# Expert choices of batches 2 and 3 spread over more slots, and their gate matrices turned one place later

## The chip, the core and the metric

The kernel runs on one core of a Trainium2 chip. A core has five engines that take their instructions in order and wait for one another by semaphores: TensorE (PE: matrix products and transposes), VectorE (DVE), ScalarE (ACT), GpSimd (POOL) and SyncE (SP, which here only issues transfers). The metric is the time of one execution on the device in microseconds; a lower time is better.

## The reference

The input is x, four batches of 750 rows of 64. Three stages follow each other for each batch:

```python
h = _L0_tok_ref(x, W_qry, W_key, v, b)            # additive attention over windows of 9 rows -> 742 rows
h = h + _L0_attn_ref(_layernorm(h), ...)          # one head, 742 x 742 scores, bias by distance
h = h + _L0_ffn_ref(_layernorm(h), gate_w, gate_b, W1, b1, W2, b2)
# the last one, for E = 8 experts:
probs = jax.nn.softmax(xf @ gate_w + gate_b)
top2_vals, top2_idx = jax.lax.top_k(probs, 2)
cw = zeros((N, 8)).at[arange(N)[:, None], top2_idx].add(top2_vals)
out = sum over e of cw[:, e, None] * (gelu(xf @ W1[e] + b1[e]) @ W2[e] + b2[e])
```

Every expert is computed for every row, and the gate matrix cw (zero but for the two best experts of a row) weighs the results.

## The kernel before, in words

The 742 rows of a batch lie in 6 tiles of 126, and a batch is worked in two halves of 378 and 364 columns. Everything is in float32. The program is written by hand for each engine; nothing is moved by a scheduler. First comes the window attention, then attention over 24 tiles (n = 0 to 23), and last the expert stage, in slots k = 0 to 73. Slot k of the expert stage is written `S0 + k` with S0 = 24, or `x(k)` in the tables.

**TensorE in the expert stage.** Slot k (below 64) issues `up(k)`, expert k % 8 on half k // 8 (L1397). Every fourth slot, 7, 11, 15 and so on, issues four `down` products (L1405), of slots k - 7 to k - 4. These four are called down group G0 (slot 7), G1 (slot 11), and so on to G15 (slot 67); G2 is in slot 15, G3 in 19, G5 in 27, G6 in 31, G7 in 35, G9 in 43, G10 in 47, G12 in 55. In the trace each product is two matmul instructions, so a group is x8. In slots 19, 23, 31, 39, ... follows `y_rows` (L1415), which turns a finished half. ScalarE computes one GELU for each up (L1067).

**VectorE in the expert stage.** `gated(p)` (L869), called gating p here, adds the bias to the results of downs 2p and 2p + 1 and multiplies them by the gates; it stands in slot 7 + 2p. The products go to two PSUM banks in turn, so down group Gj may start only after gating 2j - 2, and its second half only after gating 2j - 1. GpSimd adds the experts of a half up (`gather`, L469), after each gating but the first of a half. `y_down` (L884, L886) adds a turned half to the residual.

**The steps between.** The second normalisation, the gate logits and the choice of experts of batch b are cut into small steps, and four tables say in which slot which engine does them. On VectorE a batch has 37 steps, run by `post(b, step)`: 0 to 2 moments of the attention's output, 3 to 9 moments of the sum (L731, L580 to L590), 10 to 15 the six normalised tiles (L744), and 16 to 36 the choice of experts (L773 to L818), of which the last, L818, writes `cws`. The choice is a chain: nearly each step reads what the one before wrote. In a slot the steps of two batches alternate, and they stand ahead of that slot's gating. On TensorE, part 0 and 1 of a batch turn the normalised tiles (L1340), part 2 makes the logits (L1348), part 3 turns `cws` into rows of gates (L1353). They all use PSUM bank 7, so each waits until the one before it in the program was read. On ScalarE part 0 and 1 copy the turned tiles (L1029), part 2 is the exponential or tanh (L1036), part 3 copies the turned gates to `frow` (L1040). GpSimd has two parts, with a power (L454, L460) and broadcasts over 384 columns (L455 to L457).

**The gates' way.** When ScalarE has written `frow`, SyncE writes it to DRAM (`gate_rows<-frow`), and loads it back in eight transfers, each row of gates spread over 64 partitions (L343, into gb for batches 0 and 2, into qk for 1 and 3). Gating 16 is the first that needs batch 2's gates, gating 24 the first that needs batch 3's.

A table is read by `by_slot` (TensorE, ScalarE: one slot for each part, in order) or `in_turns` (VectorE: one slot for each step).

Of the kernel before, what the change touches and what calls it, by code (L numbers as in the profile page):

```python
# [50 lines left out]
def by_slot(*batches):  # L51

    slots = {}
    for b, parts in enumerate(batches):
        for part, slot in enumerate(parts):
            slots.setdefault(slot, []).append((b, part))
    return slots
# [11 lines left out]
def audio_tower(nc, xrow, xcol, w_qry, w_key, tok_v, tok_b, ln1_g, ln1_b, qkv_w, qkv_b, rtable, scale,  # L69
# [5 lines left out]
    with ExitStack() as ctx:  # L75
# [155 lines left out]
        def x(*slots):  # L231

            return tuple(S0 + n for n in slots)

        PE_POST = by_slot((15, 15.5, 16, 22), (22.5, 23) + x(3, 15.5), x(11, 11.5, 15, 27), x(27.5, 31, 31.5, 43.5))

        ACT_POST = by_slot((15, 16, 18, 22), (22, 23) + x(3, 16), x(11, 12, 17, 26), x(28, 32, 34, 44))

        DVE_POST = in_turns((10,) * 3 + (12,) * 7 + (14,) * 6 + (17,) * 4 + (18,) * 3 + (19,) * 3 + (20,) * 7 + (21,) * 4,
                            (15,) * 3 + (19,) * 3 + (20,) * 4 + (21,) * 6 + x(0) * 3 + x(2) * 7 + x(4) * 4 + x(6) * 3
                            + x(10) * 2 + x(12) * 2,
                            (22,) * 3 + x(2) * 7 + x(6) * 4 + x(8) * 2 + x(14) * 4 + x(16) * 4 + x(18) * 4 + x(20) * 2
                            + x(22) * 3 + x(24) * 4,
                            x(10) + x(12) * 2 + x(18) + x(20) * 2 + x(22) * 4 + x(26) * 4 + x(28) * 2 + x(34) * 5
                            + x(36) * 4 + x(38) * 4 + x(40) * 4 + x(42) * 4)

        POOL_POST = by_slot((9, 12), (15, 20), (22,) + x(2), x(13, 23))

# [652 lines left out]
        def _(act):  # L903
# [63 lines left out]
            def half_high(u):  # L967

                b, kind, h = 2 + u // 6, u % 6 // 2, u % 2
                c = slice(HALF * h, HALF * h + HALF)  # L970
                if kind == 2:
                    return
                act.wait_ge(half_mm, u + 1)
                if kind == 0:
                    ins = nc.scalar.activation(hS[:, b - 2, c], ps[:, 7, 0:HALF], ACT.Copy)
                if kind == 1:
                    ins = nc.scalar.activation(kS[:, b, c], ps[:, 7, 0:HALF], ACT.Identity, bias=qkc[:, 1:2])
                ins.then_inc(half_h, 1)
# [40 lines left out]
            def sums_out(g):  # L1019
                act.wait_ge(pv_mm, g + 1)  # L1020
                at_least(act, o_mm, g)
                nc.scalar.activation(oT[:, :], ps[:, 4 if g == NG - 1 else 6, 0:GT * P], ACT.Copy).then_inc(oT_ev, 1)

            def post(b, part):

                if part < 2:
                    h = part
                    act.wait_ge(n3T_mm, 2 * b + h + 1)
                    nc.scalar.activation(nS[:, b, HALF * h:HALF * h + HALF], ps[:, 7, 0:HALF],  # L1029
                                         ACT.Copy).then_inc(nS_ev, 1)  # L1030
                if part == 2:
                    act.wait_ge(lg_shift, b + 1)
                    if b < GELU:
                        nc.scalar.activation(pt[:, 1, :, :], pt[:, 0, :, :], ACT.Exp).then_inc(lg_exp, 1)
                    else:
                        nc.scalar.activation(pt[:, 1, :, :], pt[:, 0, :, :], ACT.Tanh, scale=0.25).then_inc(lg_exp, 1)  # L1036
                if part == 3:
                    act.wait_ge(cwT_mm, b + 1)
                    at_least(act, gate_out, 16 * b)
                    nc.scalar.activation(frow[0:E * NT, 0:P], ps[0:E * NT, 7, 0:P], ACT.Copy).then_inc(cw_h, 1)  # L1040
# [3 lines left out]
            for n in range(B * NT):  # L1044
# [7 lines left out]
                for u in HALVES.get(n, ()):  # L1052
                    half_high(u)
                for b, part in ACT_POST.get(n, ()):
                    post(b, part)
# [3 lines left out]
            for k in range(KC):  # L1059
                if k == 4:  # L1060
                    sums_out(NG - 1)
                for b, part in ACT_POST.get(S0 + k, ()):
                    post(b, part)
# [10 lines left out]
        def _(pe):  # L1074
# [157 lines left out]
            def half_step(u):  # L1232

                b, kind, h = 2 + u // 6, u % 6 // 2, u % 2
                if u == 0:
                    pe.wait_ge(q_out, 2)
                if u > 0:
                    pe.wait_ge(*((half_h, high_copies(u - 1)) if (u - 1) % 6 < 4 else (half_l, low_copies(u - 1))))
                if kind == 0:
                    pe.wait_ge(n1_pool, b)  # L1240
                    for i in range(3):
                        ins = tp(ps[:, 7, P * i:P * i + P],
                                 n1[:, b % 2, 3 * h + i, :, :].rearrange("p d c -> p (d c)"), ident[0:P, 0:P])
                else:
                    rows = slice(C * h, C * h + C)
                    ins = mm(ps[:, 7, 0:HALF], wqk[rows, 2 - kind, :, :].rearrange("p d c -> p (d c)"),  # L1246
                             hS[rows, b - 2, HALF * h:HALF * h + HALF], start=True, stop=True)
                ins.then_inc(half_mm, 1)
# [80 lines left out]
            def post(b, step):  # L1329

                if not last_post:
                    pe.wait_ge(half_l, low_copies(11))
                if last_post:
                    c, s = last_post[-1]
                    pe.wait_ge(*((nS_ev, 2 * c + s + 1), (nS_ev, 2 * c + s + 1), (lg_read, c + 1), (cw_h, c + 1))[s])
                last_post.append((b, step))
                if step < 2:
                    pe.wait_ge(n3_done, 2 * b + step + 1)
                    for i in range(3):
                        ins = tp(ps[:, 7, P * i:P * i + P],  # L1340
                                 n3[b][:, 3 * step + i, :, :].rearrange("p d c -> p (d c)"), ident[0:P, 0:P])
                    ins.then_inc(n3T_mm, 1)
                elif step == 2:
                    pe.wait_ge(nS_ev, 2 * b + 2)
                    if b == 0:
                        pe.wait_ge(ffnw_in, FFNW)
                    for i in range(NT):
                        ins = mm(ps[0:P, 7, E * i:E * i + E], nS[0:C, b, P * i:P * i + P], gatew[0:C, :], start=True,  # L1348
                                 stop=True)
                    ins.then_inc(lg_mm, 1)  # L1350
                else:
                    pe.wait_ge(cw_done, b + 1)
                    tp(ps[0:TALL, 7, 0:P], cws[:, :], ident[0:P, 0:P]).then_inc(cwT_mm, 1)  # L1353
# [5 lines left out]
            for n in range(B * NT):  # L1359
# [14 lines left out]
                for u in HALVES.get(n, ())[-1:]:  # L1374
                    if n % GT:
                        half_step(u)
                for b, step in PE_POST.get(n - 0.5, ()):
                    post(b, step)
# [6 lines left out]
                for u in HALVES.get(n, ())[-1:]:  # L1385
                    if n % GT == 0:
                        half_step(u)
                for b, step in PE_POST.get(n, ()):
                    post(b, step)


            def up(k):
                n, e = k // E, k % E
                b, hf = n // 2, n % 2
                rows, w = slice(C * (e % 2), C * (e % 2) + C), WIDE[hf]
                at_least(pe, gelu_done, k - 3)
                mm(ps[:, k % 4, 0:w], w1s[rows, e, :], nS[rows, b, HALF * hf:HALF * hf + w], start=True,  # L1397
                   stop=True).then_inc(up_mm, 1)
# [86 lines left out]
```

## Time and profile before

| | us |
|---|---|
| median of 3 runs | 187.61 (187.22 to 187.71) |
| the profiled execution, its own time | 187.74 |
| its span in the trace | 186.0 |
| TensorE busy | 171.6 |
| VectorE busy | 130.1 |
| ScalarE busy | 111.7 |
| GpSimd busy | 60.7 |

The span is what the engines' records cover; 1.7 us of the execution's time lie around it. A shorter span is a shorter time by the same amount. The share of busy time is a mean over stages: in the expert stage the engines take turns in being the one that is waited for, so it is read as a timeline, engine by engine.

### The profile page before, as it was taken

To read this page: it belongs to the slowest core of one execution; us is meant where nothing else is said; L and a number is where in the kernel's file an instruction comes from. 1 tells how busy PE (TensorE), PEld (TensorE's weight loads), DVE (VectorE), ACT (ScalarE), POOL (GpSimd) and SP (SyncE) were. 2 spreads that over 40 slices of the span, in tenths; PEclk is the share of its full clock that TensorE was granted. 3 is DMA by queue.
4 is the path that set the end of the run, shared out by engine and by line. 5 is a ranking of instruction groups with operands and counts; after the bars stand their busy time and mean duration, and the time that the engine had idled before them with its cause. 6 is when DMAs were issued, how large, how long until landed. Compare 5 with 4: busy or idle time off the path is not lost.

```text
span 186.0 us, 3698 instructions
## 1 busy us (share of the span) xinstructions
PE 171.6 (92%) x1252; PEld 97.1 (52%) x1252; DVE 130.1 (70%) x406; ACT 111.7 (60%) x231; POOL 60.7 (33%) x82
## 2 busy tenths in 40 slices
PE   5998899879997999999999898999979899989994
PEld 5654349347874554547455644643624364343443
DVE  4289697768657667565795598189899967963660
ACT  0378659246536779677586857876554546647540
POOL 4000000400700615964308003733673642344320
PEclk9999999999999999999999999999999999999998
DMA  4317139700000000000000000490029187018701
GB/s 111 90 18 159 19 17 214 91 0 4 2 0 4 0 0 4 0 7 0 0 0 4 0 2 4 110 229 1 4 69 239 35 224 156 0 39 231 157 18 23
DMA packets 17299, 10.61 MB, mean 57 GB/s; under 512 B 11650, under 2 KB 16898, under 8 KB 17280
## 3 DMA queue, kind: packets, MB, share of 16 engines
q1 hardware_dynamic: 16672, 10.31, 25.1%
q8 instruction: 10, 0.16, 0.4%
q10 hardware_dynamic: 608, 0.06, 0.2%
q14 instruction: 9, 0.07, 0.1%
HBM read 9.51 MB, written 0.86 MB: 56 GB/s over the span
## 4 chain that ended last, share of the span: by engine, by line
PE 73%; DVE 15%; issue 6%; ACT 4%; POOL 0%; DVEq 0%; POOLq 0%
PE ps L1314 9%; PE ps L1397 9%; PE ps L1286 8%; PE ps L1405 7%; PE ps L1118 5%; PE ps L1300 5%; PE ps L1083 3%; PE ps L1170 3%; PE ps L1348 3%; PE ps L1246 3%; PE ps L1173 2%; PE ps L1229 2%; PE ps L1252 2%; PE ps L1340 2%; PE ps L1324 2%
## 5 line engine op out<-in xcount | busy, mean ns | idle before, releaser
L1067 ACT ACTIVATE ts<-ps,b1s 128x378 f32<-128x378 f32 (+1 forms) x64 | 31.8, 570 | 17.9 <-PE ps L1397 17.9
L690 DVE CUSTOM_DVE_ANT_0 ts<-ps,hankel 126x742 f32<-126x742 f32 x24 | 22.3, 930 | 14.2 <-PE ps L1286 13.4
L1006 ACT ACTIVATE xT<-ts,nmax 126x742 f32<-126x742 f32 x24 | 21.9, 913 | 12.5 <-DVE nmax L690 12.5
L1405 PE MATMUL ps<-ts,w2s 128*64 128x378 f32 (+1 forms) x128 | 24.2, 489 | 1.6 <-DVE kbuf L869 1.3
L400 POOL TENSOR_TENSOR ln<-ln,half_neg 126x6 f32<-126x6 f32 x4 | 5.9, 1479 | 59.0 <-DVE ln L590 59.0
L1397 PE MATMUL ps<-nS,w1s 64*128 64x378 f32 (+1 forms) x128 | 24.5, 497 | 0.0
L1015 ACT ACTIVATE pT<-ps 126x384 f32<-126x384 f32 (+1 forms) x48 | 20.5, 480 | 4.7 <-PE ps L1300 4.3
L1286 PE MATMUL ps<-kS,qk 64*126 64x372 f32 x96 | 22.3, 503 | 0.4 <-DVE qk L651 0.4
L1314 PE MATMUL ps<-pT,vals 126*64 126x378 f32 x96 | 18.6, 496 | 0.5 <-issue 0.3
L1300 PEld LDWEIGHTS ps<-ident,xT 62*126 62x126 f32 (+1 forms) x288 | 12.4, 138 | 10.2 <-issue 8.3
L1300 PE MATMUL ps<-ident,xT 62*126 62x62 f32 (+1 forms) x288 | 15.9, 231 | 1.2 <-ACT pT L1015 1.2
L371 DVE TENSOR_TENSOR ts<-qbuf,kbuf 128x765 f32<-128x765 f32 x18 | 16.0, 951 | 1.0 <-ACT kbuf L920 1.0
L1397 PEld LDWEIGHTS ps<-nS,w1s 64*128 64x128 f32 x128 | 11.4, 185 | 8.1 <-ACT ts L1067 2.3
L469 POOL TENSOR_TENSOR ts<-ts 128x378 f32<-128x378 f32 x12 | 10.8, 900 | 13.9 <-DVE ts L869 13.6
L1405 PEld LDWEIGHTS ps<-ts,w2s 128*64 128x64 f32 x128 | 7.5, 135 | 14.0 <-issue 8.6
L932 ACT ACTIVATE ts<-ts 128x765 f32<-128x765 f32 (+1 forms) x14 | 13.5, 1013 | 1.9 <-DVE ts L371 1.9
L1118 PE MATMUL ps<-ts,v 128*64 128x378 f32 x72 | 12.6, 489 | 0.8 <-ACT ts L932 0.7
L469 POOL TENSOR_TENSOR kbuf<-kbuf 128x364 f32<-128x364 f32 x9 | 7.8, 870 | 12.0 <-DVE kbuf L869 11.9
L460 POOL TENSOR_TENSOR ln<-ln,half_neg 126x6 f32<-126x6 f32 x4 | 5.3, 1331 | 16.2 <-DVE ln L590 16.2
L1314 PEld LDWEIGHTS ps<-pT,vals 126*64 126x64 f32 x96 | 5.6, 135 | 9.4 <-issue 7.5
L1286 PEld LDWEIGHTS ps<-kS,qk 64*126 64x126 f32 x96 | 8.8, 187 | 1.7 <-issue 0.7
L454 POOL TENSOR_TENSOR ln<-ln,half_neg 126x6 f32<-126x6 f32 x4 | 5.3, 1332 | 13.2 <-DVE ln L725 13.2
(174 smaller groups left out, 304.8 us busy)
## 6 DMA issues: line engine op xcount, KB each, us to landing
gb<-gate_rows SPq DMA_DIRECT2D x16, 189.0 KB, 4.2
qk<-gate_rows SPq DMA_DIRECT2D x16, 189.0 KB, 4.0
xT<-in_x_columns SPq DMA_DIRECT2D x2, 375.0 KB, 3.6
hankel<-table_ext SPq DMA_DIRECT2D x1, 675.3 KB
xr<-in_x SPq DMA_DIRECT2D x4, 157.5 KB
w1s<-in_L_ffn_W SPq DMA_DIRECT2D x2, 256.0 KB
out<-h SPq DMA_DIRECT2D x3, 157.5 KB
w2s<-in_L_ffn_W SPq DMA_DIRECT2D x1, 256.0 KB
```

The source lines that it names most:

```text
L371: return eng.tensor_tensor(ts[:, k % TS, r, :].rearrange("p (g i) -> p g i", i=WIN), q, key.to_broadcast([128, GROUPS, WIN]), ALU.add)
L469: ins = nc.gpsimd.tensor_tensor(yg[n % 2][:, 0, c], yg[n % 2][:, 0, c], yg[n % 2][:, q, c], ALU.add)
L690: nc.vector.tensor_tensor_reduce(out=sc[:, i % 2, :].rearrange("p (h m) -> p h m", h=2), in0=s, in1=bias, scale=-1.0, scalar=BIG, op0=ALU. ...
L1006: nc.scalar.activation(pr[:, i % 2, 0:NW], sc[:, i % 2, :], ACT.Exp, bias=nmax[:, i % 2:i % 2 + 1], scale=-1.0, accum_out=rsum[:, i:i + 1] ...
L1015: nc.scalar.activation(pT[:, g % 2, :, t, q], ps[0:P, 4 + h, 0:NT * w].rearrange("p (m n) -> p m n", n=w), ACT.Copy).then_inc(pT_ev, 1)
L1067: nc.scalar.activation(ge[:, k % RG, 0:w], ps[:, k % 4, 0:w], ACT.Gelu, bias=b1s[:, k % E:k % E + 1]).then_inc(gelu_done, 1)
L1118: ins = mm(ps[C * h:C * h + C, 2 * j, 0:HALF], v9[:, res, :], ts[:, k % TS, r, c0:c0 + HALF], start=res == 0, stop=res == WIN - 1)
L1286: ins = mm(ps[0:P, 2 * (i % 2) + h, 0:MH + 1], qS[b][rows, P * i:P * i + P], kS[rows, b, (MH - 1) * h:(MH - 1) * h + MH + 1], start=True, ...
L1300: ins = tp(ps[0:P, 4 + h, w * m:w * m + w], pr[q, i % 2, P * m:P * m + P], ident[q, q])
L1314: ins = mm(ps[side:side + C, bank, 0:GT * P], vals[:, b, m, :], pT[:, g % 2, m, :, :].rearrange("p t n -> p (t n)"), start=(m < 2), stop=( ...
L1397: mm(ps[:, k % 4, 0:w], w1s[rows, e, :], nS[rows, b, HALF * hf:HALF * hf + w], start=True, stop=True).then_inc(up_mm, 1)
L1405: mm(ps[side:side + C, 4 + k // 2 % 2, 0:w], w2s[:, k % E, :], ge[:, k % RG, 0:w], start=True, stop=True).then_inc(down_mm, 1)
```

## The change

Three tables change, and no instruction is added or taken away. On TensorE, turning the gates (part 3) of batch 2 goes from slot 27 to slot 31, and that of batch 3 from slot 43.5 (behind the downs of slot 43) to slot 47 (ahead of its downs). On ScalarE the copies follow, from 26 to 30 and from 44 to 46, and the tanh of batch 2 from 17 to 18. On VectorE the choice of batch 2 goes from 4, 4, 4, 2, 3, 4 steps in slots 14 to 24 to 2, 3, 2, 3, 4, 3, 2, 2 steps in slots 14 to 28; that of batch 3 from 5, 4, 4, 4, 4 in slots 34 to 42 to 3, 4, 4, 4, 3, 3 in slots 34 to 44. One of batch 3's normalised tiles goes from slot 26 to slot 28.

```diff
-        PE_POST = by_slot((15, 15.5, 16, 22), (22.5, 23) + x(3, 15.5), x(11, 11.5, 15, 27), x(27.5, 31, 31.5, 43.5))
+        PE_POST = by_slot((15, 15.5, 16, 22), (22.5, 23) + x(3, 15.5), x(11, 11.5, 15, 31), x(27.5, 31, 31.5, 47))
...
-                            (22,) * 3 + x(2) * 7 + x(6) * 4 + x(8) * 2 + x(14) * 4 + x(16) * 4 + x(18) * 4 + x(20) * 2
-                            + x(22) * 3 + x(24) * 4,
```

VectorE, from the logits of batch 2 (slot 14) to gating 6. kbuf<-ps is a gating, pt and pm hold the choice of experts. Before:

```order
L773 TENSOR_TENSOR pt<-ps,gateb 126x48
L777 TENSOR_REDUCE pm<-pt 126x6
L779 TENSOR_TENSOR pt<-pt,pm 126x48
L782 SCALAR_TENSOR_TENSOR pt<-pt,rank 126x48
L869 SCALAR_TENSOR_TENSOR kbuf<-ps,b2c,gb 128x364
L785 TENSOR_REDUCE pm<-pt 126x6
L787 TENSOR_TENSOR pt<-pt,pm 126x48
L789 SCALAR_TENSOR_TENSOR pt<-pt 126x48
L791 TENSOR_REDUCE pm<-pt 126x6
L869 SCALAR_TENSOR_TENSOR kbuf<-ps,b2c,gb 128x364
```

The same place in the changed kernel:

```order
L773 TENSOR_TENSOR pt<-ps,gateb 126x48
L777 TENSOR_REDUCE pm<-pt 126x6
L869 SCALAR_TENSOR_TENSOR kbuf<-ps,b2c,gb 128x364
L779 TENSOR_TENSOR pt<-pt,pm 126x48
L782 SCALAR_TENSOR_TENSOR pt<-pt,rank 126x48
L785 TENSOR_REDUCE pm<-pt 126x6
L869 SCALAR_TENSOR_TENSOR kbuf<-ps,b2c,gb 128x364
L787 TENSOR_TENSOR pt<-pt,pm 126x48
L731 BN_STATS st<-xr 126x6 x2
L789 SCALAR_TENSOR_TENSOR pt<-pt 126x48
L869 SCALAR_TENSOR_TENSOR kbuf<-ps,b2c,gb 128x364
```

Gating 4 now has two steps of the choice ahead of it instead of four; three steps instead of four stand between gating 4 and gating 5, and the steps taken out come later, some of them behind pairs of moments (L731).

TensorE, slots 24 to 31 (row L1353 turns the gates of batch 2, the L1340 rows turn the normalised tiles of batch 3). Before:

```order
L1397 MATMUL ps<-nS,w1s 128x364 x4
L1353 MATMUL ps<-ident,cws 72x126
L1405 MATMUL ps<-ts,w2s 64x378 x4
L1340 MATMUL ps<-ident,n 128x126 x3
L1397 MATMUL ps<-nS,w1s 128x364 x4
L1340 MATMUL ps<-ident,n 128x126 x3
L1405 MATMUL ps<-ts,w2s 64x364 x4
```

And in the changed kernel:

```order
L1397 MATMUL ps<-nS,w1s 128x364 x4
L1405 MATMUL ps<-ts,w2s 64x378 x4
L1340 MATMUL ps<-ident,n 128x126 x3
L1397 MATMUL ps<-nS,w1s 128x364 x4
L1353 MATMUL ps<-ident,cws 72x126
L1340 MATMUL ps<-ident,n 128x126 x3
L1405 MATMUL ps<-ts,w2s 64x364 x4
```

The turning of batch 2's gates stood ahead of G5; it now stands ahead of G6, right before the second turning of tiles, which uses the same bank.

VectorE, from gating 17 to gating 19, where the choice of batch 3 ends. Before (h<- rows are y_down):

```order
L869 SCALAR_TENSOR_TENSOR ts<-ps,b2c,gb 128x378
L884 TENSOR_TENSOR h<-ps,xr 126x192
L886 TENSOR_TENSOR h<-ps,h 126x192
L811 TENSOR_REDUCE pm<-pt 126x6
L813 RECIPROCAL pm<-pm 126x6
L815 TENSOR_TENSOR pt<-pt,pm 126x48
L818 TENSOR_TENSOR cws<-pt 126x6x8
L869 SCALAR_TENSOR_TENSOR ts<-ps,b2c,gb 128x378 x2
```

And in the changed kernel:

```order
L869 SCALAR_TENSOR_TENSOR ts<-ps,b2c,gb 128x378
L884 TENSOR_TENSOR h<-ps,xr 126x192
L886 TENSOR_TENSOR h<-ps,h 126x192
L806 SCALAR_TENSOR_TENSOR pt<-pt 126x48
L808 TENSOR_TENSOR pt<-pt 126x48
L811 TENSOR_REDUCE pm<-pt 126x6
L869 SCALAR_TENSOR_TENSOR ts<-ps,b2c,gb 128x378
L813 RECIPROCAL pm<-pm 126x6
L815 TENSOR_TENSOR pt<-pt,pm 126x48
L818 TENSOR_TENSOR cws<-pt 126x6x8
L869 SCALAR_TENSOR_TENSOR ts<-ps,b2c,gb 128x378
```

The chain's last step L818 stood ahead of gating 18 and now stands behind it, and two more steps stand behind y_down.

## Rows read from the trace of the kernel before

**Rows 1.** Busy us by stretch: PE, PEld, DVE, ACT, POOL, then clock, DMA, GB/s.

```profile
135.00:140.00 5.00, 3.65 (x21) 1.49 (x23) 4.83 (x14) 2.36 (x6) 3.39 (x4) 1.00 0.38 87
```

**Rows 2.** Timeline, PE: start, duration, engine, line, tiles [wait before, who ended it].

```profile
133.27 1.44 PE L1405 MATMUL ps<-ts,w2s 128*64 128x364 f32 x8
...
138.59 0.83 PE L1405 MATMUL ps<-ts,w2s 128*64 128x364 f32 x4 [1.29 <-DVE kbuf L869]
...
145.66 0.27 PE L1353 MATMUL ps<-ident,cws 126*72 126x126 f32 x1 [0.49 <-DVE cws L818]
...
147.68 0.51 PE L1340 MATMUL ps<-ident,n 126*128 126x126 f32 x3 [0.32 <-DVE n L744]
...
150.08 1.44 PE L1405 MATMUL ps<-ts,w2s 128*64 128x364 f32 x8
...
154.72 1.44 PE L1405 MATMUL ps<-ts,w2s 128*64 128x364 f32 x8
...
157.56 1.75 PE L1405 MATMUL ps<-ts,w2s 128*64 128x378 f32 x8
...
163.29 0.27 PE L1353 MATMUL ps<-ident,cws 126*72 126x126 f32 x1 [0.63 <-DVE cws L818]
...
164.91 1.44 PE L1405 MATMUL ps<-ts,w2s 128*64 128x364 f32 x8
...
171.08 1.49 PE L1405 MATMUL ps<-ts,w2s 128*64 128x378 f32 x8
```

**Rows 3.** Timeline, DVE, same columns.

```profile
133.99 0.75 DVE L779 TENSOR_TENSOR pt<-pt,pm 126x48 f32<-126x48 f32 x1
134.86 0.96 DVE L782 SCALAR_TENSOR_TENSOR pt<-pt,rank 126x48 f32<-126x48 f32 x1
135.74 0.58 DVE L869 SCALAR_TENSOR_TENSOR kbuf<-ps,b2c,gb 128x364 f32<-128x364 f32 x1
...
137.86 0.59 DVE L869 SCALAR_TENSOR_TENSOR kbuf<-ps,b2c,gb 128x364 f32<-128x364 f32 x1
...
141.66 0.57 DVE L869 SCALAR_TENSOR_TENSOR kbuf<-ps,b2c,gb 128x364 f32<-128x364 f32 x1
...
156.14 0.20 DVE L787 TENSOR_TENSOR pt<-pt,pm 126x48 f32<-126x48 f32 x1
156.37 0.95 DVE L789 SCALAR_TENSOR_TENSOR pt<-pt 126x48 f32<-126x48 f32 x1
...
157.72 0.59 DVE L869 SCALAR_TENSOR_TENSOR kbuf<-ps,b2c,qk 128x364 f32<-128x364 f32 x1
...
162.90 0.24 DVE L818 TENSOR_TENSOR cws<-pt 126x48 f32<-126x48 f32 x1
...
172.01 1.25 DVE L869 SCALAR_TENSOR_TENSOR ts<-ps,b2c,qk 128x378 f32<-128x378 f32 x2 [1.66 <-PE ps L1405]
```

**Rows 4.** Timeline, POOL, same columns.

```profile
134.76 0.99 POOL L456 TENSOR_TENSOR qbuf<-qbuf,g2b 126x384 f32<-126x384 f32 x1
135.83 1.00 POOL L457 TENSOR_TENSOR xr<-qbuf,h 126x384 f32<-126x384 f32 x1
136.78 0.86 POOL L469 TENSOR_TENSOR ts<-ts 128x378 f32<-128x378 f32 x1
...
156.30 0.95 POOL L469 TENSOR_TENSOR kbuf<-kbuf 128x364 f32<-128x364 f32 x1 [3.20 <-DVE kbuf L869]
```

**Rows 5.** Timeline, ACT, same columns: two GELUs, and the copy of batch 3's gates.

```profile
155.25 1.04 ACT L1067 ACTIVATE ts<-ps,b1s 128x378 f32<-128x378 f32 x2
...
163.60 0.27 ACT L1040 ACTIVATE frow<-ps 48x126 f32<-48x126 f32 x1 [1.01 <-PE ps L1353]
```

**Rows 6.** Timeline of SyncE's queue: batch 3's gates out, then back in.

```profile
163.89 0.31 SPq L333 DMA_DIRECT2D gate_rows<-frow  x1
165.40 5.55 SPq L343 DMA_DIRECT2D qk<-gate_rows  x8
```

**Rows 7.** The page, part 6: a gate load, KB, median us from issue to landing.

```profile
qk<-gate_rows SPq DMA_DIRECT2D x16, 189.0 KB, 4.0
```

More of the change, by code:

```diff
@@ L233, in x @@
             return tuple(S0 + n for n in slots)
-        PE_POST = by_slot((15, 15.5, 16, 22), (22.5, 23) + x(3, 15.5), x(11, 11.5, 15, 27), x(27.5, 31, 31.5, 43.5))
-        ACT_POST = by_slot((15, 16, 18, 22), (22, 23) + x(3, 16), x(11, 12, 17, 26), x(28, 32, 34, 44))
+        PE_POST = by_slot((15, 15.5, 16, 22), (22.5, 23) + x(3, 15.5), x(11, 11.5, 15, 31), x(27.5, 31, 31.5, 47))
+        ACT_POST = by_slot((15, 16, 18, 22), (22, 23) + x(3, 16), x(11, 12, 18, 30), x(28, 32, 34, 46))
         DVE_POST = in_turns((10,) * 3 + (12,) * 7 + (14,) * 6 + (17,) * 4 + (18,) * 3 + (19,) * 3 + (20,) * 7 + (21,) * 4,
@@ L243, in audio_tower @@
                             + x(10) * 2 + x(12) * 2,
-                            (22,) * 3 + x(2) * 7 + x(6) * 4 + x(8) * 2 + x(14) * 4 + x(16) * 4 + x(18) * 4 + x(20) * 2
-                            + x(22) * 3 + x(24) * 4,
-                            x(10) + x(12) * 2 + x(18) + x(20) * 2 + x(22) * 4 + x(26) * 4 + x(28) * 2 + x(34) * 5
-                            + x(36) * 4 + x(38) * 4 + x(40) * 4 + x(42) * 4)
+                            (22,) * 3 + x(2) * 7 + x(6) * 4 + x(8) * 2 + x(14) * 2 + x(16) * 3 + x(18) * 2 + x(20) * 3 + x(22) * 4
+                            + x(24) * 3 + x(26) * 2 + x(28) * 2,
+                            x(10) + x(12) * 2 + x(18) + x(20) * 2 + x(22) * 4 + x(26) * 3 + x(28) * 3 + x(34) * 3
+                            + x(36) * 4 + x(38) * 4 + x(40) * 4 + x(42) * 3 + x(44) * 3)
         POOL_POST = by_slot((9, 12), (15, 20), (22,) + x(2), x(13, 23))
```

## The prediction

> **What bounds the kernel now.** I first read the busy time by stretch. From 135 to 140 us TensorE is busy 3.65 us of 5 and VectorE 4.83, the others at most 3.39 [rows 1]: here the matrix engine waits for VectorE. The timeline of TensorE then gives the waits one by one [rows 2]. In the expert stage they are: 1.29 us ahead of the second half of G3, for gating 5; 0.49 us ahead of the turning of batch 2's gates, for L818; 0.32 us ahead of the turning of batch 3's tiles, for L744; some 0.3 us inside G8 (1.75 us, where G12 takes 1.49); and 0.63 us ahead of the turning of batch 3's gates, again for L818. That is 3.0 us in all. From G10 at 164.91 us on I found no wait in TensorE's timeline, and the last product ends the kernel. So whatever G10 gains or loses is what the kernel gains or loses, as long as no new wait arises behind it, and I work out G10's new start.
>
> Third, the timelines of VectorE and GpSimd side by side. A step of the choice lasts 0.20 us when undisturbed, and the next, which reads it, starts 0.23 us after it (156.14, 156.37). But L779, L782 and L789 last 0.75, 0.96 and 0.95 us [rows 3]. Each of the last two ends 0.07 us after a GpSimd operation does: L782 at 135.82 against L456 at 135.75, L789 at 157.32 against the gather at 157.25 [rows 3, 4]. So a step of two SBUF inputs is held while GpSimd works, whatever its own size. A gating, which reads PSUM, lasts 0.57 to 0.59 us whether GpSimd works or not. And L787 at 156.14, 0.16 us ahead of the gather at 156.30, was not held: the first step behind a gating gets in before that gating's gather, the second does not.
>
> The Trainium skill says why (SBUF — State Buffer, Who interferes with whom): a VectorE instruction with two SBUF inputs shares a read interface with GpSimd, and whoever issues first has it for the whole instruction. The holds above agree with it.
>
> **The change, part by part.** No instruction is added. Each stage below is worked out from the start of the one before.
>
> 1. Gatings 4 and 5. Before, gating 4 stood behind L779 and L782, both held, and started at 135.74. Now only two steps stand ahead of it, done before 133.99 [rows 3], and it waits for its two downs. A gating that waits for its downs starts 0.93 us after the group does (171.08, 172.01) [rows 2, 3], so gating 4 starts at 133.27 + 0.91 to 0.93 = 134.18. A gating's record is 0.59 long and the next one's begins 0.08 before its end (135.82 against 135.74), so L779 comes up at 134.69. L456 starts on GpSimd at 134.76 [rows 4]. **Here the forecast forks.** If L779 gets in (A), only L782 is held, until 135.82, L785 follows, and gating 5 starts at 135.97. If L779 is held until 135.82, L782 is held by L457 until 136.83 + 0.07 = 136.90 (B), and gating 5 starts at 137.05. Before it started at 137.86 [rows 3]. L779 is 0.07 us ahead of L456; the nearest rows are one that got in at 0.16 ahead and one that was held at 0.07 behind (156.14 and 156.37 against 156.30). 0.07 ahead lies nearer to the first, so I take A, with little confidence. By the Trainium skill's rule above, that the first to issue has it, the sum would be A's (186.87); by the held case it would be B's (187.94).
>
> The first half of G3 ends at 137.30 (138.59 less 1.29), so its second half starts there or a little earlier (A), or at 137.78 (B), instead of 138.59.
>
> 2. Up to gating 7. GpSimd still works on L457 and a gather until 137.64 [rows 4] and then on the gathers of gatings 5 and 6, taken at 0.83 each (0.86 and 0.95 in rows 4, the longer one where a step had got in), and these hold L789, L793 and L795 in turn. Adding them up, A: gating 6 at 137.63, behind L789; L793 held to 138.6, L795 to 139.5, gating 7 at 139.45. B: 138.55, 140.2, and 140.52. Before: 141.66 [rows 3]. So gating 7 gains 2.2 us or 1.1 us, but five steps of the choice (L785 to L804) that stood ahead of it have gone behind.
>
> 3. From gating 7 to the turning of batch 3's tiles. Before, 147.68 - 141.66 = 6.02 us [rows 2, 3]. Now nine steps of the choice lie between instead of seven, two more at 0.24 each; alternating with moments and tiles hides some 0.2 of it. 6.3 us, so the turning is at 145.78 (A) or 146.85 (B). TensorE has done G4 and G5 by then (G5 ends near 144.8 or 145.85) and stands 1.0 us: the wait that G5 had for L818 is gone, and one for L744 is there in its place.
>
> 4. From that turning to G6. Before, 150.08 - 147.68 = 2.40 us [rows 2]. Now the turning of batch 2's gates stands between (0.27), and behind it the second turning of tiles has to wait until ScalarE has copied the gates out of bank 7. ScalarE copies them behind two GELUs of that up group: the first of these starts 0.91 us after the ups (taken as for a gating after its downs), two take 1.04 less a tail of 0.11, the copy 0.27 [rows 5]. So the turning is released 0.47 (a turning of 0.51 less its tail) + 0.91 + 0.93 + 0.27 + 0.07 for the semaphore = 2.65 us after the first one, and G6 comes 0.47 later, at 3.12. This costs 0.72. G6 starts at 148.90 (A) or 149.97 (B) instead of 150.08.
>
> 5. G6 to G7: the same work, 154.72 - 150.08 = 4.64 us. G7 starts at 153.54 or 154.61.
>
> 6. From G7 to G10, 10.19 us before. Gating 14 starts 0.91 after G7. Behind it stand L782 (gets in), L785, L787 and L789 instead of L787 to L793; L787 is held by the gather, which starts 0.68 us after a gating does (0.16 after the step behind it, rows 3 and 4) and lasts 0.95, so gating 15 starts at G7 + 2.7, where it was at 157.72 - 154.72 = 3.0 [rows 2, 3]. The 0.3 us inside G8 goes. From gating 15 to the end of L818 (162.90 + 0.24) it was 163.14 - 157.72 = 5.42 us. Now two more steps (L791, L793) stand there: 0.48; gating 18 too: 0.51; and three steps are held, L793 by 0.6, L806 by 0.2 and L815 by 0.65, where one was held by 0.4: 1.1 more (estimates, from where each gather would stand: 0.68 to 1.53 us after its gating's start). Less 0.1 that alternation hides: 7.4 us. L815 is the worst of them: it is the second step behind gating 18, and stands in the chain that TensorE waits for. TensorE starts the turning 0.15 later (163.29) and G10 0.25 after that, an estimate from the turning's 0.27: 2.7 + 7.4 + 0.15 + 0.25 = 10.5 us, bounds 10.2 (the holds as before) and 11.0 (each a whole gather). TensorE's own work there, with the up group now ahead of the turning, would be done about 1.1 us before L818. That is a loss of 0.3.
>
> 7. Sum. A: 153.54 + 10.5 = 164.04, 0.87 us earlier than 164.91. B: 154.61 + 10.5 = 165.11, 0.20 later.
>
> 8. The gates' way. SyncE writes batch 3's gates 0.60 us after the turning and loads them back from 2.11 us after it [rows 2, 6]; the second load follows 0.6 later and lands 4.0 after issue [rows 7]: 6.7 us. Before: 163.29 + 6.7 = 170.0, needed by gating 24 at 172.01, 2.0 to spare. The turning is now at 163.79 (A, 0.25 ahead of G10) while gating 24 comes at 172.01 - 0.87 = 171.14: landed at 170.49, with 0.65 to spare. In B it is the same. Hidden, but thinly. Batch 2's gates, about 2 us later than before, have over 3 us to spare. ScalarE's copy ahead of GELU 46 delays that GELU by under 0.5 us, and its result is needed a whole group later: hidden. The tanh of batch 2, one slot later, has L802 two slots behind it: hidden.
>
> **The rivals.**
> - B, slower than before. L779 is held by L456. For it: the gating's record overlaps L779's first 0.08 us, so that L779 may in fact read only at 134.77, when L456 has begun. Against: the 0.16 us case above. It gives 187.74 + 0.20 = 187.94, and from 0.3 us more of holds, anywhere between gating 5 and L818, it is measurably slower.
> - C, the later stages cost less than I added. If the copy releases bank 7 without a wait, and L815 gets in ahead of its gather (it comes up 0.06 us behind it), 0.45 and 0.65 us come back: A gives 185.8 to 186.4. Against: both waits follow from order in the program, not from chance.
> - D, batch 3's gates land late. From a landing 0.65 us later than I have it, TensorE waits for gating 24. A median of 4.0 us says nothing of the spread of single loads, so I take 0 to 1 us for its price: 187 to 188.5.
>
> **How the numbers follow.** The profiled execution took 187.74 us, 0.13 above the median; A gives 186.87 by it and 186.74 by the median, and I write 186.8. Chances: A 0.48 (186.4 to 187.3), B 0.34 (187.6 to 188.5), C 0.08, D 0.10. A measurement can tell 0.3% from no change, which is 0.56 us: faster is below 187.05, slower above 188.17. From A come 0.38 of faster and 0.10 of same; from B 0.23 same and 0.11 slower; C is faster; D gives 0.04 and 0.06. Together faster 0.46, same 0.37, slower 0.17. The range is 186.2 to 188.2: it holds A, the larger part of B and the nearer half of C and D. A's own range is 186.4 to 187.3.
>
> **What would show it.** In the changed trace: gating 4 near 134.2; L779 at 134.7 either short or over 1 us (A or B); no wait inside G3, or 0.6 us; about 1 us of waiting ahead of the first turning of batch 3's tiles, and 0.4 to 0.5 ahead of the second, for ScalarE; L815 held for over 0.8 us with over 1 us of TensorE waiting ahead of the turning of batch 3's gates; no wait of gatings 16 and 24 for a transfer. The prediction is wrong if TensorE's waits between 133 and 165 us do not add up to 2.0 to 3.4 us, or if there is a wait behind G10.

## The result, and the profile after

The changed kernel takes 186.30 us (median of 15 runs, 185.67 to 187.07). The kernel before, run beside it, takes 187.03 us (15 runs, 186.61 to 188.15). The ratio is 0.994, with a 95% interval of 0.9924 to 0.9957: faster by 0.4 to 0.8%, or 1.1 us. The two medians lie only 0.7 us apart (their quotient is 0.996); single runs scatter by as much as the gain. A second comparison, of other runs, gave 186.38 against 187.63 us, 0.9934 (0.991 to 0.9958).

Single runs of one kernel spread by over 1 us, and the traces show where at least a part of that lies: G2 itself starts anywhere from 132.2 to 133.6 us in the traces of this study, while from G2 to G10 the two traces of the changed kernel give 30.55 and 30.53 us, and the two of the kernel with batch 2's part alone 30.18 and 30.16. (Of the kernel before there is one trace.) So below I read each trace from the start of G2 (the down group of slot 15, at 133.27 before and 132.69 after), and not from the start of the span. From G2 to G10 it was 31.64 us before and is 30.55 after, 1.09 us less. From G10 to the end it is 21.09 and 21.06. That is the whole of the gain; the rest of the 1.7 us between the two spans lies ahead of G2, where the programs are the same.

First the stretch that showed VectorE as the bound in [rows 1]: busy us of the changed kernel, columns as there.

```profile
135.00:140.00 5.00, 4.98 (x31) 2.20 (x29) 4.91 (x18) 3.50 (x8) 4.13 (x6) 1.00 0.37 109
```

TensorE went from 3.65 to 4.98 us of 5, with VectorE as busy as before: its steps fill the stretch as they did, but the gatings, which TensorE needs, no longer stand behind so many of them. (G2 starts 0.58 us earlier here. In the 5 us that lie as far behind G2 as the stretch of [rows 1] did, 134.42 to 139.42, TensorE is busy 4.98 us too.) The timeline of TensorE in the changed kernel, as in [rows 2]:

```profile
132.69 1.44 PE L1405 MATMUL ps<-ts,w2s 128*64 128x364 f32 x8
...
135.76 1.45 PE L1405 MATMUL ps<-ts,w2s 128*64 128x364 f32 x8
...
142.47 1.75 PE L1405 MATMUL ps<-ts,w2s 128*64 128x378 f32 x8
144.96 0.51 PE L1340 MATMUL ps<-ident,n 126*128 126x126 f32 x3 [0.74 <-DVE n L744]
...
146.83 0.30 PE L1353 MATMUL ps<-ident,cws 126*72 126x126 f32 x1
147.54 0.54 PE L1340 MATMUL ps<-ident,n 126*128 126x126 f32 x3 [0.41 <-ACT frow L1040]
148.01 1.44 PE L1405 MATMUL ps<-ts,w2s 128*64 128x364 f32 x8
...
152.65 1.44 PE L1405 MATMUL ps<-ts,w2s 128*64 128x364 f32 x8
...
163.04 0.27 PE L1353 MATMUL ps<-ident,cws 126*72 126x126 f32 x1 [1.12 <-DVE cws L818]
163.24 1.44 PE L1405 MATMUL ps<-ts,w2s 128*64 128x364 f32 x8
```

The wait of 1.29 us inside G3 is gone (one row of x8 at 135.76), and so is the one ahead of G5. So is a shorter one that the kernel before had inside G4, for a GELU:

```profile
142.38 0.86 PE L1405 MATMUL ps<-ts,w2s 128*64 128x378 f32 x4 [0.23 <-ACT ts L1067]
```

In their place TensorE waits 0.74 us for the tiles, after some 0.3 us inside G5 (1.75 us), 0.41 us for ScalarE's copy, and 1.12 us for L818 of batch 3, where it was 0.63. On VectorE, as in [rows 3]:

```profile
133.59 0.60 DVE L869 SCALAR_TENSOR_TENSOR kbuf<-ps,b2c,gb 128x364 f32<-128x364 f32 x1 [0.21 <-PE ps L1405]
134.11 0.20 DVE L779 TENSOR_TENSOR pt<-pt,pm 126x48 f32<-126x48 f32 x1
134.42 0.83 DVE L782 SCALAR_TENSOR_TENSOR pt<-pt,rank 126x48 f32<-126x48 f32 x1
135.28 0.20 DVE L785 TENSOR_REDUCE pm<-pt 126x6 f32<-126x48 f32 x1
135.40 0.59 DVE L869 SCALAR_TENSOR_TENSOR kbuf<-ps,b2c,gb 128x364 f32<-128x364 f32 x1
...
160.88 0.60 DVE L869 SCALAR_TENSOR_TENSOR ts<-ps,b2c,gb 128x378 f32<-128x378 f32 x1
161.40 0.18 DVE L813 RECIPROCAL pm<-pm 126x6 f32<-126x6 f32 x1
161.62 0.99 DVE L815 TENSOR_TENSOR pt<-pt,pm 126x48 f32<-126x48 f32 x1
162.65 0.25 DVE L818 TENSOR_TENSOR cws<-pt 126x48 f32<-126x48 f32 x1
```

and GpSimd beside it, as in [rows 4]:

```profile
134.19 1.00 POOL L456 TENSOR_TENSOR qbuf<-qbuf,g2b 126x384 f32<-126x384 f32 x1
...
161.56 0.98 POOL L469 TENSOR_TENSOR ts<-ts 128x378 f32<-128x378 f32 x1 [1.14 <-DVE ts L869]
```

L779 came up 0.08 us ahead of L456 and got in: that is case A of the prediction. L782, behind it, was held until L456 ended. L815 came up 0.06 us behind the gather of gating 18 and was held for its whole length, 0.99 us instead of 0.21, with TensorE waiting for it.

### The profile page after: what moved, and what is told of

It reads as the page before. It is cut to its first block, busy times and chain, and to the rows that moved or that the text cites. A ratio compares the mean times of both kernels' runs of the same rounds, so it can differ in the third digit from the quotient of the medians.

```text
span 184.3 us, 3698 instructions
## 1 busy us (share of the span) xinstructions
PE 170.6 (93%) x1252; PEld 96.8 (53%) x1252; DVE 129.2 (70%) x406; ACT 111.8 (61%) x231; POOL 60.9 (33%) x82
## 4 chain that ended last, share of the span: by engine, by line
PE 65%; DVE 19%; issue 7%; ACT 4%; POOL 4%; DVEq 0%; POOLq 0%; ACTq 0%
PE ps L1286 8%; PE ps L1314 8%; PE ps L1405 6%; PE ps L1118 5%; PE ps L1397 5%; PE ps L1300 5%; PE ps L1170 3%; PE ps L1083 3%; PE ps L1246 3%; PE ps L1173 2%; PE ps L1229 2%; PE ps L1348 2%; DVE ts L869 2%; PE ps L1252 2%; PE ps L1425 1%
## 5 line engine op out<-in xcount | busy, mean ns | idle before, releaser
L460 POOL TENSOR_TENSOR ln<-ln,half_neg 126x6 f32<-126x6 f32 x4 | 5.3, 1332 | 16.1 <-DVE ln L590 16.1
```

## The experiments

All were compared with the kernel before on the same chip. "Time" is the median and the ratio to the kernel before with its interval; the stretches are read from each run's trace.

| kernel | time, us | ratio | G2 to G6 | G7 to G10 | G2 to G10 | G10 to end |
|---|---|---|---|---|---|---|
| before | 187.03 | | 16.81 | 10.20 | 31.64 | 21.09 |
| changed | 186.30 | 0.994 (0.9924 to 0.9957) | 15.33 | 10.59 | 30.55 | 21.06 |
| batch 2's part alone | 185.80 | 0.9912 (0.9878 to 0.9947) | 15.33 | 10.21 | 30.18 | 21.06 |
| batch 3's part alone | 187.53 | 1.0008 (0.9985 to 1.0031) | 16.83 | 10.58 | 32.05 | 21.06 |
| memset of 128 ahead of L779 | 186.62 | 0.9945 (0.9922 to 0.9967) | 15.32 | 10.58 | 30.53 | 21.08 |
| memset of 320 | 186.39 | 0.9933 (0.9907 to 0.996) | 15.34 | 10.59 | 30.57 | 21.07 |
| two reductions there | 187.43 | 0.9991 (0.9973 to 1.0009) | 16.32 | 10.58 | 31.53 | 21.07 |
| batch 2 turned in slot 27 | 186.54 | 0.995 (0.9928 to 0.9972) | 15.54 | 10.58 | 30.76 | 21.06 |
| tiles behind G6 | 186.23 | 0.9926 (0.9901 to 0.9951) | 14.36 | 11.05 | 30.51 | 21.08 |
| chain ends in slot 42 | 186.09 | 0.9916 (0.9892 to 0.994) | 15.31 | 9.69 | 29.64 | 21.68 |
| both of these | 186.38 | 0.9913 (0.9885 to 0.9942) | 14.37 | 9.96 | 29.42 | 21.69 |
| eight steps in slot 34 | 184.94 | 0.9861 (0.983 to 0.9892) | 15.31 | 9.48 | 29.42 | 21.06 |

G6 to G7 is 4.64 us in all but the two kernels with the tiles behind G6, where it is 5.09. The rows stand against four groups of runs of the kernel before. Their medians are 187.03 (for the changed kernel), 187.44 (the two parts alone, the memset of 128, slot 27), 187.89 (the memset of 320, tiles behind G6, slot 42, both) and 187.63 us (two reductions, eight steps), so the ratios and the stretches compare better than the medians do.

### Which half of the change makes the gain

Batch 2's part alone, as a difference to the changed kernel (here and below the table edits are shortened to the entries that differ):

```diff
-  PE   x(27.5, 31, 31.5, 47)     ACT  x(28, 32, 34, 46)
+  PE   x(27.5, 31, 31.5, 43.5)   ACT  x(28, 32, 34, 44)
-  DVE, batch 3: ... x(34) * 3 + x(36) * 4 + x(38) * 4 + x(40) * 4 + x(42) * 3 + x(44) * 3
+  DVE, batch 3: ... x(34) * 5 + x(36) * 4 + x(38) * 4 + x(40) * 4 + x(42) * 4
```

> Batch 2's steps spread and turned late as in the changed kernel; batch 3's choice, turning and copy back in their old slots (34 to 42, 43.5, 44). My theory: the whole gain is batch 2's, and batch 3's part of the change costs 0.4 us, since it puts L815 behind gating 18, where the gather holds it. From the start of G2 to the start of G10 it was 31.64 us before and 30.55 after the change; here it should be 30.15, the time 0.4 us below the changed kernel's. Rival (later turnings are good in themselves, since TensorE then has an up group to do ahead of them): 30.9 to 31.2, slower than the changed kernel.

It took 30.18 us from G2 to G10, less than the changed kernel. The rival is out. Batch 3's part alone is the mirror of it, these three tables' batch 3 entries put into the kernel before. (The one normalised tile that goes from slot 26 to 28 belongs to batch 2's part alone in this split, and was not tried by itself.)

> The kernel before, with batch 3's choice in 3, 4, 4, 4, 3, 3 steps and its turning in slot 47. My theory: G2 to G10 grows from 31.64 to about 32.0 us (the 0.3 us inside G8 goes, but L818 comes some 0.7 later against G7), the time is 0.3 to 0.4 us above the kernel before. Rival: the wait of 0.63 us ahead of the turning and the 0.3 inside G8 both go, 30.7 us, 0.9 us faster.

It took 32.05 us, 0.4 more than before. The time does not tell it from the kernel before (1.0008, interval 0.9985 to 1.0031), the trace does. Its timeline on TensorE:

```profile
165.11 0.27 PE L1353 MATMUL ps<-ident,cws 126*72 126x126 f32 x1 [1.12 <-DVE cws L818]
```

The same 1.12 us wait as in the changed kernel, so it comes from batch 3's part and from nothing that batch 2's part did. The first half of the change gains 1.46 us, the second gives 0.37 to 0.41 back. Batch 2's part was run again on the chip of the last group, beside the changed kernel:

> Batch 2's part alone once more, on the same chip as the changed kernel and the version with eight steps in slot 34: 0.4 us below the changed kernel if the difference of their traces (30.15 against 30.55 us from G2 to G10) is the difference of their times, 0.7 above the version with eight steps.

> The changed kernel on this chip, beside the two others: 1.1 us (0.6%) below the kernel before, by the 1.09 us from G2 to G10.

185.80 and 186.38 us, with 30.16 and 30.53 us from G2 to G10: 0.6 us apart by the medians and 0.37 by the traces. The intervals of the ratios, 0.9906 (0.9878 to 0.9933) and 0.9934 (0.991 to 0.9958), overlap, so the times alone do not settle it; the traces do, twice.

### The spread or the late turning

```diff
-  DVE, batch 2: ... x(22) * 4 + x(24) * 3 + x(26) * 2 + x(28) * 2      PE x(11, 11.5, 15, 31)   ACT x(11, 12, 18, 30)
+  DVE, batch 2: ... x(22) * 4 + x(24) * 7                              PE x(11, 11.5, 15, 27)   ACT x(11, 12, 18, 26)
```

> The changed kernel, but the last seven steps of batch 2's choice stand together in slot 24 and its gates are turned in slot 27, as before, with ScalarE's copy in slot 26. My theory (the spread of the first steps makes the gain, the late turning keeps G5 free at the cost of a wait for ScalarE later): TensorE waits about 1.3 us ahead of the turning and not ahead of the second turning of tiles; G6 comes 0.4 to 0.5 us later than in the changed kernel, G2 to G10 is 31.0 us, 0.45 us slower than the changed kernel but still 0.6 us faster than before. Rival (the late turning makes the gain): G2 to G10 is back at 31.6 us, as before.

```profile
144.42 0.27 PE L1353 MATMUL ps<-ident,cws 126*72 126x126 f32 x1 [1.29 <-DVE cws L818]
144.62 1.49 PE L1405 MATMUL ps<-ts,w2s 128*64 128x378 f32 x8
146.43 0.51 PE L1340 MATMUL ps<-ident,n 126*128 126x126 f32 x3 [0.32 <-DVE n L744]
...
148.39 0.51 PE L1340 MATMUL ps<-ident,n 126*128 126x126 f32 x3
```

The waits are where I expected them, 1.29 and 0.32 us, and none for ScalarE. G6 comes 0.21 us later against G2 than in the changed kernel, not 0.45. So the spread of the first steps is worth about 1.3 of batch 2's 1.5 us, and the title's other half, the late turning, about 0.2: TensorE has to wait for VectorE either way, ahead of one turning or the other.

### The fork at L779

The prediction hung on L779 getting in 0.07 us ahead of L456. Three kernels put something ahead of L779 of batch 2, in a tile that nothing else uses, so that it comes up behind L456's start.

```diff
                 elif part == 11:
+                    if b == 2:
+                        nc.vector.memset(idle[:, :], 0.0)        # idle: 128 columns, then 320
...
+                    for i in range(2 if b == 2 else 0):          # the third, instead of the memset
+                        nc.vector.tensor_reduce(idle[:, i, :], rk, AX.X, ALU.max)
```

> The changed kernel with one memset of 128 columns (some 0.15 us) into a tile of its own ahead of L779 of batch 2, so that L779 comes up after GpSimd's L456 has begun. Theory A/B (who comes first has the way): L779 is held for about 1 us, L782 for another, gating 5 starts 1.1 us later, and the first turning of batch 3's tiles and all behind it 1.1 us later: G2 to G10 31.6 us, about 1.1 us slower than the changed kernel, no faster than the kernel before. Rival (the hold is one of many and VectorE's queue makes up for it): 0.15 us later at gating 5 and 0 to 0.2 us at G10.

It was not held. The longer memset:

> The changed kernel with a memset of 320 columns (some 0.37 us) ahead of L779 of batch 2. In the run before, 128 columns put L779's start 0.08 us behind L456's and it was not held. Theory (L779 some 0.27 us behind L456 is held until L456's end, L782 until L457's end): gating 5 starts 1.1 us later, G2 to G6 16.3 to 16.4 us instead of 15.33, G2 to G10 31.6 us, no faster than before the change. Rival (L779 is never held by L456, or VectorE's queue makes up for it): gating 5 0 to 0.3 us later, G2 to G6 15.3 to 15.6.

Again not. VectorE, then GpSimd, in that run (the added lines move the numbers by 3 and 1: L782 is L779, L785 is L782, L457 is L456):

```profile
134.84 0.33 DVE L781 MEMSET idle<- 126x320 f32 x1
135.08 0.14 DVE L782 TENSOR_TENSOR pt<-pt,pm 126x48 f32<-126x48 f32 x1
135.34 0.55 DVE L785 SCALAR_TENSOR_TENSOR pt<-pt,rank 126x48 f32<-126x48 f32 x1
```

```profile
134.82 1.00 POOL L457 TENSOR_TENSOR qbuf<-qbuf,g2b 126x384 f32<-126x384 f32 x1
```

L779 came up 0.26 us behind L456 and lasted 0.14 us; the step after it was held. Gating 5 starts 2.72 us after G2, and G2 to G6 is 15.34 us: the rival's numbers. So how far L779 comes behind L456's start is not what decides. Whether L456 never holds it, as the rival says, was the next question. Then the two reductions in place of the memset:

> The changed kernel with two small reductions of a constant tile (some 0.25 us together) ahead of L779 of batch 2, in place of the memset. The reductions were never held by GpSimd in any trace. If it was the memset that kept the way open for L779 behind it, L779 is now held until L456 ends, gating 5 starts about 1.1 us later, G2 to G6 is 16.3 us and G2 to G10 31.6. If L779 is not held by L456 whatever stands ahead of it, G2 to G6 stays at 15.3 to 15.4 and gating 5 starts where it did.

```profile
134.02 0.30 DVE L781 TENSOR_REDUCE idle<-rank 126x6 f32<-126x48 f32 x2
134.24 0.91 DVE L782 TENSOR_TENSOR pt<-pt,pm 126x48 f32<-126x48 f32 x1
135.27 0.98 DVE L785 SCALAR_TENSOR_TENSOR pt<-pt,rank 126x48 f32<-126x48 f32 x1
136.28 0.20 DVE L788 TENSOR_REDUCE pm<-pt 126x6 f32<-126x48 f32 x1
136.40 0.59 DVE L872 SCALAR_TENSOR_TENSOR kbuf<-ps,b2c,gb 128x364 f32<-128x364 f32 x1
```

```profile
134.10 1.00 POOL L457 TENSOR_TENSOR qbuf<-qbuf,g2b 126x384 f32<-126x384 f32 x1
135.17 1.01 POOL L458 TENSOR_TENSOR xr<-qbuf,h 126x384 f32<-126x384 f32 x1
```

```profile
137.13 0.83 PE L1408 MATMUL ps<-ts,w2s 128*64 128x364 f32 x4 [0.62 <-DVE kbuf L872]
```

This is case B. L779 (here L782), 0.14 us behind L456 (here L457), is held for 0.91 us, the step behind it for 0.98, gating 5 starts 3.80 us after G2 instead of 2.71, G3 waits 0.62 us inside, and G2 to G10 is 31.53 us. Two reductions of 0.2 us on constants, whose results nobody reads, cost the whole gain of the change: 0.9991 (0.9973 to 1.0009) of the kernel before. Of the 1.09 us that gating 5 is late, 0.99 arrive at G6 and 0.98 at G10; the queue behind makes up for next to nothing.

### Waits taken away one by one

The chain of batch 3 ended ahead of gating 18:

```diff
-  DVE, batch 3: ... x(34) * 3 + x(36) * 4 + x(38) * 4 + x(40) * 4 + x(42) * 3 + x(44) * 3
+  DVE, batch 3: ... x(34) * 3 + x(36) * 4 + x(38) * 4 + x(40) * 4 + x(42) * 6
```

> The changed kernel, but L813, L815 and L818 of batch 3 stand in slot 42, ahead of gating 18, and not in slot 44 behind it; the turning stays in slot 47. Theory (L815 behind gating 18 is held by that gating's gather, and that and the gating itself are what TensorE waits for): L815 lasts 0.2 us, gating 18 starts 0.7 us later and harms nobody, TensorE's wait ahead of the turning goes, G7 to G10 is 9.6 us instead of 10.59, G2 to G10 29.6, 0.9 us faster than the changed kernel. Rival (gating 18, late, makes G10 wait as long): G7 to G10 10.2 to 10.6.

```profile
162.19 0.28 PE L1353 MATMUL ps<-ident,cws 126*72 126x126 f32 x1
162.67 1.45 PE L1405 MATMUL ps<-ts,w2s 128*64 128x364 f32 x8 [0.20 <-ACT ts L1067]
164.65 0.55 PE L1415 MATMUL ps<-ident,ts 128*126 128x128 f32 x3 [0.53 <-POOL ts L469]
```

L815 lasted 0.21 us and TensorE no longer waited for L818: 9.69 us to G10. But gating 18, pushed back by three steps, started 0.7 us later behind G7 than in the changed kernel, and its gather with it. The gather of gating 19 came behind that one and ended no sooner behind G7 than before (11.6 against 11.7 us), though G10 now came 0.9 us sooner, and TensorE waited 0.53 us for it to turn that half. "Harms nobody" was wrong: G10 to the end grew to 21.68 us.

ScalarE's copy out of the way of the second turning of tiles, in the kernel with batch 2's part alone:

```diff
-  PE x(27.5, 31, 31.5, 43.5)   ACT x(28, 32, 34, 44)
+  PE x(27.5, 31.5, 35, 43.5)   ACT x(28, 32, 36, 44)
```

> The kernel with batch 2's part alone, and batch 3's second turning of tiles moved from ahead of G6 to behind it (31.5), its logits from slot 31.5 to slot 35, its tanh from 34 to 36. If TensorE's 0.4 us wait for ScalarE's copy is what stage 4 costs, it goes: G2 to G10 29.75 us instead of 30.18. Rival (the logits, now later, make VectorE's choice of batch 3 late, and gating 14 waits behind it): the 0.4 us come back between G7 and G10, 30.2 us or more.

The wait went (G2 to G6 14.36 us, of which 0.5 us is the turning that moved), and all of it came back, and more: the logits now end with the up group, VectorE starts the choice 5.3 us after G6 starts instead of 3.45, and gating 14 and 15 stand behind it. TensorE waits inside G8 for gating 15:

```profile
157.64 0.86 PE L1405 MATMUL ps<-ts,w2s 128*64 128x378 f32 x4 [0.88 <-DVE kbuf L869]
```

G2 to G10 is 30.51 us, 0.33 worse than without. The rival was right. Both changes together:

> Both: batch 3's chain ending in slot 42, its second turning of tiles behind G6 and its logits in slot 35. Theory, if the two waits are independent: G2 to G10 29.2 us, 1.3 us faster than the changed kernel. Rival (the later logits delay the choice, whose end is now what G10 is near to waiting for): 29.6 us or more, no gain over the kernel with the chain ending in slot 42 alone.

It takes 29.42 us from G2 to G10, 0.2 better than the chain's end alone and 0.2 worse than I had, and the wait behind G10 stays. In time it is no better than batch 2's part alone.

### More steps into an idle place

In the changed kernel VectorE stands 1.34 us after the third step of batch 3's choice, waiting for G7's first downs:

```profile
152.00 0.21 DVE L779 TENSOR_TENSOR pt<-pt,pm 126x48 f32<-126x48 f32 x1
153.56 0.60 DVE L869 SCALAR_TENSOR_TENSOR kbuf<-ps,b2c,qk 128x364 f32<-128x364 f32 x1 [1.34 <-PE ps L1405]
```

GpSimd is idle there too (from 151.04 to 154.23), so steps would cost 0.24 us each and would not be held. The change spread steps away from this place; they belong into it.

```diff
-  DVE, batch 3: ... x(34) * 3 + x(36) * 4 + x(38) * 4 + x(40) * 4 + x(42) * 3 + x(44) * 3
+  DVE, batch 3: ... x(34) * 8 + x(36) * 3 + x(38) * 4 + x(40) * 3 + x(42) * 3
```

> The changed kernel with batch 3's choice in 8, 3, 4, 3, 3 steps in slots 34 to 42 (instead of 3, 4, 4, 4, 3, 3 in slots 34 to 44); turning in slot 47. VectorE stood 1.35 us after L779 in slot 34, waiting for G7's downs, so five more steps there cost nothing. Theory: G7 to G10 is 9.3 to 9.4 us instead of 10.59, with no wait for gathers behind G10 (21.1 us to the end, where the kernel with the chain ending in slot 42 had 21.7), G2 to the end 50.4 to 50.5 us against 51.6 of the changed kernel and 51.2 of batch 2's part alone; the time 1.1 to 1.2 us below the changed kernel's. Rival (TensorE needs more of VectorE than the holds: gatings come too late by their own sum): G7 to G10 10.2, no better than batch 2's part alone.

It takes 184.94 us, 0.9861 (0.983 to 0.9892), against 186.38 for the changed kernel and 185.80 for batch 2's part alone on the same chip. Its interval lies clear of the first's and just overlaps the second's (0.9878 to 0.9933); from G2 to G10 it is 0.7 us ahead of that one. G7 to G10 is 9.48 us, G10 to the end 21.06. TensorE's timeline:

```profile
154.96 1.70 PE L1405 MATMUL ps<-ts,w2s 128*64 128x378 f32 x8
...
161.36 0.30 PE L1353 MATMUL ps<-ident,cws 126*72 126x126 f32 x1
161.59 1.45 PE L1405 MATMUL ps<-ts,w2s 128*64 128x364 f32 x8
```

No wait ahead of the turning; 0.2 us are left inside G8. G2 to the end is 50.48 us, 1.1 less than the changed kernel, as expected; G7 to G10 is 0.1 longer than I had, where L795 and L799 are still held (0.95 and 0.82 us).

## Why the prediction was right or wrong

The mechanism was that of case A, which I had taken as the likeliest at 0.48. TensorE's waits between 133 and 165 us add up to 2.3 us, and 2.7 with what G5 and G9 took over their 1.49, within the 2.0 to 3.4 that I had given, and there is none behind G10. What failed is the forecast of the change: it was counted from a wrong level (187.61 us, measured as 187.03), and the sum had the gain at 0.87 us where the traces have 1.09, above all by step 3. That 186.30 lies inside the wide range says little: it lies just outside A's own range (186.4 to 187.3) and inside rival C's (185.8 to 186.4), though both waits that C had gone are there in the trace. Times below are counted from G2's start.

- **The level, wrong.** Part "How the numbers follow" took 187.61 us, the median of three runs, for the kernel before. Fifteen runs put it at 187.03 and later groups between 187.4 and 187.9: its spread is as large as the gain. 186.8 was meant as 0.8 below the kernel before and is only 0.2 below the 187.03 it was then compared with, while the kernel gained 0.7 by the medians and 1.1 by the ratio. This step failed: a median of three runs was taken as the level with no allowance for its scatter. The difference should have had its own line, with the range that comes from three runs.
- **What bounds the kernel.** The list of TensorE's waits left out the 0.23 us inside G4 (at 142.38); it is gone in the changed kernel. And "a step of two SBUF inputs is held while GpSimd works" was too wide on one side and too narrow on the other. While GpSimd computed its power on 6 columns (L460, 1.33 us from 144.18 in the trace before), L815, of two SBUF inputs, took 0.21 us at 145.03. And L802, with one tensor as input, took 0.78 us at 140.70 beside the gather of 140.48, and 0.18 to 0.19 us elsewhere.
- **Step 1, the fork.** Gating 4 started at +0.90 (I had 0.91), L779 at +1.42 and was not held, gating 5 at +2.71 (2.70), no wait in G3. Right, but in part by luck: 0.08 us decided it, and the reason was only the distance to the nearest rows, 0.16 ahead and 0.07 behind. The memsets show that how far behind L456 it comes does not decide alone. Case B's price, 1.07 us, was measured as 0.99 (16.32 against 15.33 us to G6).
- **Step 2.** Gating 6 at +4.37 (4.36), gating 7 at +6.26 (6.18). L793, which I had as held, got in between two gathers (0.19 us long at 137.94), and L795 was held as foreseen.
- **Step 3, mis-sized.** From gating 7 to the turning I had 6.3 us; it was 144.96 - 138.95 = 6.01. Nine steps of the choice took as long as seven had (6.02 us before): those that alternate with moments and tiles hid more than the 0.2 us I allowed. This 0.3 us is more than the 0.22 by which the forecast gain was short; step 4 added 0.07, and the small misses of steps 2 (0.08) and 6 (0.09) went the other way. (The sum also has the turning at 145.78 where 139.45 + 6.3 is 145.75.) TensorE's standing there was 0.74 us and 0.3 inside G5, 1.0 together as forecast.
- **Step 4.** 148.01 - 144.96 = 3.05 us for 3.12. TensorE waited 0.41 us for the copy, which starts 0.91 us behind the first GELU.

```profile
146.32 1.02 ACT L1067 ACTIVATE ts<-ps,b1s 128x364 f32<-128x364 f32 x2 [0.32 <-PE ps L1397]
147.23 0.26 ACT L1040 ACTIVATE frow<-ps 48x126 f32<-48x126 f32 x1
```

- **Step 5.** 4.64 us, as forecast.
- **Step 6.** 10.59 us for 10.5. L787 was 0.71, L793 0.83, L806 0.42 and L815 0.99 us long: the four I had named. That this half of the change costs 0.3 to 0.4 us is shown by the kernel with batch 3's part alone.
- **Step 7.** The sum was a gain of 0.87 us for A; it is 1.09.
- **Step 8, wrong in size.** I gave batch 3's gates 0.65 us to spare. They had about 0.1:

```profile
163.64 0.31 SPq L333 DMA_DIRECT2D gate_rows<-frow  x1
165.74 5.49 SPq L343 DMA_DIRECT2D qk<-gate_rows  x8
```

From the write's issue to the first load it was 2.10 us, where it was 1.51 before [rows 6]. The second load was issued at 166.35 and took 3.9 us, so it landed at about 170.3; gating 24 started at 170.37. Rival D's late landing was missed by 0.1 us. In two other kernels with the turning in slot 47, the one with the memset of 320 and the one with eight steps in slot 34, it did become a wait, 0.2 and 0.14 us at gating 24, still hidden behind TensorE's up group:

```profile
171.21 1.13 DVE L872 SCALAR_TENSOR_TENSOR ts<-ps,b2c,qk 128x378 f32<-128x378 f32 x2 [1.88 <-DMA qk<-gate_rows]
...
168.83 1.13 DVE L869 SCALAR_TENSOR_TENSOR ts<-ps,b2c,qk 128x378 f32<-128x378 f32 x2 [1.81 <-DMA qk<-gate_rows]
```

From its issue to the first load, the write of batch 3's gates took 2.1 to 2.4 us in the ten traces with the turning in slot 47, and 1.5 us in the four with the turning behind slot 43. The DMA rows of the traces tell the two apart. In all ten a packet of the queue that the profile calls "instruction" moved during the write; here it is in the changed kernel, between 163.64 and 165.74 (queue, packets, MB, share of the DMA engines):

```profile
q14 instruction: 1, 0.01, 1.5%
```

In none of the four did one, nor in any of the fourteen writes of batch 2's gates, all 1.5 us long. In every trace such a packet moves 0.9 to 1.6 us after G10 starts. A write issued 1 us ahead of G10 has landed by then, one issued 0.2 to 0.5 us behind G10's start has not. That this packet is what holds the write up is likely from this, but no run moved the one without the other. Moving the turning back in the best version would be the next thing to do.

- **Rival C** asked for L815 to get in and for the copy not to be waited for. Neither came by itself; both could be had by moving steps (9.69 us to G10; 14.36 us to G6), and each gave part or all of it back at another place. Only the kernel with eight steps in slot 34 had L815 unheld (0.21 us) and gave nothing back for it.

## What to carry to other kernels

A step of a long chain costs what stands at its place, not its own 0.2 us: ahead of a result that another engine waits for, and while GpSimd works on wide rows, it cost up to 1 us (L782 0.98, L815 0.99); where its engine stood waiting anyway it cost nothing. So before spreading a chain, look for the stretches where its engine and GpSimd are both idle and fill those first. And where run-to-run scatter is as large as the gain, count a trace from a landmark behind which two executions agree, and forecast the difference rather than the time.

## What the runs showed of the hardware

The Trainium skill's rule (SBUF — State Buffer, Who interferes with whom), that a VectorE instruction with two SBUF inputs and a GpSimd instruction that reads SBUF exclude each other and whoever issues first goes first, fits the holds shown here by the records' starts, with two exceptions. One is GpSimd's power on 6 columns, which held nothing (L815 took 0.21 us beside L460). The other I had not expected. Behind a memset in SBUF that began within 0.02 us of GpSimd's L456, a step that came up 0.08 or 0.26 us after L456's start was not held (0.14 us), while behind two reductions one that came up 0.14 us after it was held for 0.91 us. L456 itself took 0.99 to 1.00 us in all three. Whether the memset takes the shared ports and keeps the way open for the next instruction, or something else does, was not tried. On the near side of the race, the closest record that got in ahead of a gather is L744 of the changed kernel, a step with one tensor as input, 0.04 us before it (145.37 against 145.41), and that gather took 1.17 us instead of 0.85.

The second surprise is the write of the gates to DRAM: 1.5 us long, but 2.1 to 2.4 us in the ten traces where one packet of the "instruction" queue moved during it (step 8 above).
